# Score blocks of causal attention packed into full banks, and one value group a slot in the rotary attention

## The edit

The plan of the slots becomes two tables. In the causal layer a bank of 512 columns holds either one block or two blocks of a quad that together fill it, so that a quad has 5 slots and a sequence 20; one masking product covers both blocks of a bank. The rings keep their sizes. The value products of the first key tile are cut in halves, and ScalarE empties `misc` at the start of a slot and not at its end. In the rotary layer the table is that of before, 8 slots for a quad, but the eighth value group goes to slot 10 of its quad, where before two groups shared slot 9; `KEEP_AT` is 10 in both.

```diff
+FULL_BANKS = tuple(((i, n, 0),) for n in range(TPS) for i in range(2))
+CAUSAL_MAX = (((0, 3, 0),), ((1, 3, 0),), ((0, 2, 0), (0, 0, 3 * P)), ((1, 2, 0), (1, 0, 3 * P)),
+              ((0, 1, 0), (1, 1, 2 * P)))
+CAUSAL_EXP = (((0, 0, 0),), ((1, 0, 0),), ((0, 1, 0), (0, 3, 3 * P)), ((1, 1, 0), (1, 3, 3 * P)),
+              ((0, 2, 0), (1, 2, 2 * P)))
+
...
+        MAX_PLAN, EXP_PLAN = (CAUSAL_MAX, CAUSAL_EXP) if causal else (FULL_BANKS, FULL_BANKS)
+        PER_QUAD = len(EXP_PLAN)
+        SLOTS = QUADS * PER_QUAD
+        PROBS_AT = {(i, kb): (n, col) for n, bank in enumerate(EXP_PLAN) for i, kb, col in bank}
...
         if causal:
-            PVS = [(0, 0, T, 3), (1, P, T, 5), (2, 2 * P, T, 7), (3, 3 * P, T, 9)]
+            PVS = [(0, 0, T // 2, 3), (0, T // 2, T, 4), (1, P, T, 5), (3, 3 * P, T, 6), (2, 2 * P, T, 7)]
         else:
-            PVS = [(kb, hf * (T // 2), (hf + 1) * (T // 2), min(2 * kb + hf + 3, 9))
-                   for kb in range(TPS) for hf in range(2)]
+            PVS = [(kb, hf * (T // 2), (hf + 1) * (T // 2), 2 * kb + hf + 3) for kb in range(TPS) for hf in range(2)]
         NV = len(PVS)
-        LAST_OF = {kb: max(n for n, e in enumerate(PVS) if e[0] == kb) + 1 for kb in range(TPS)}
-        KEEP_AT = 10
-        SPLIT_AT = (6, 11)
+        READ_BY = [max(v for v, e in enumerate(PVS) if e[0] in [kb for _, kb, _ in bank]) + 1 for bank in EXP_PLAN]
+        WHOLE = [max(PROBS_AT[i, kb][0] for i in range(2)) + 1 for kb in range(TPS)]
+        MASKS = [kb for bank in EXP_PLAN for _, kb, _ in bank]
+        MASKED_BY = [max(n for n, k in enumerate(MASKS) if k == kb) + 1 for kb in range(TPS)]
+        KEEP_AT = PVS[-1][3]
+        SPLIT_AT = (4, 7)
 
...
         def exp_head(b, u, n):
...
+        if causal:
+            at = {"HT": 0, "Q": 2, "MAX": (9, 14, 18, 3), "K": 5, "HEADS": (11, 15, 19, 6), "OT": 8, "Y": 13, "V": 17}
+        else:
+            at = {"HT": 0, "Q": 4, "QS": 6, "K": 8, "KS": 10, "MAX": (12, 20, 28, 2), "HEADS": (18, 24, 30, 14),
+                  "OT": 16, "Y": 22, "V": 26}
...
                 def mask(u):
 
-                    kb = u % PER_QUAD // 2
+                    n = u % PER_QUAD
                     pool.wait_ge(exp_done, b.at(2 * SLOTS, 2 * u + 2))
-                    diagonal = probs[:, u % PER_QUAD, :, Q0[kb]:Q0[kb] + P]
-                    nc.gpsimd.affine_select(out=diagonal, in_=diagonal, compare_op=ALU.is_ge, fill=0.0, base=0,
-                                            pattern=[[0, 2], [1, P]], channel_multiplier=-1).then_inc(masked, 1)
+                    for _, kb, col in EXP_PLAN[n]:
+                        diagonal = probs[:, n, :, col:col + P]
+                        nc.gpsimd.affine_select(out=diagonal, in_=diagonal, compare_op=ALU.is_ge, fill=0.0, base=0,
+                                                pattern=[[0, 2], [1, P]], channel_multiplier=-1).then_inc(masked, 1)
...
                 kb, q0, q1, _ = PVS[v]
                 seq = lambda n, c: b.at(n, c + k * n)
                 if causal:
-                    pe.wait_ge(masked, seq(SLOTS, PER_QUAD * j + 2 * kb + 2))
+                    pe.wait_ge(masked, seq(QUADS * len(MASKS), j * len(MASKS) + MASKED_BY[kb]))
                 else:
-                    pe.wait_ge(exp_done, seq(2 * SLOTS, 2 * (PER_QUAD * j + 2 * kb + 2)))
+                    pe.wait_ge(exp_done, seq(2 * SLOTS, 2 * (PER_QUAD * j + WHOLE[kb])))
                 if v == 0:
 
                     wait_positive(pe, heads_kept, seq(QUADS, j))
                 par = (b.par + k) % 2
                 for h in range(4):
+                    n, col = PROBS_AT[h // 2, kb]
+                    col -= Q0[kb]
                     last = nc.tensor.matmul(out_bank[STRIP * h:STRIP * (h + 1), q0:q1], V[:, par, kb, 4 * j + h, :],
-                                            probs[:, 2 * kb + h // 2, h % 2, q0:q1], start=(v == 0),
+                                            probs[:, n, h % 2, col + q0:col + q1], start=(v == 0),
                                             stop=True, skip_group_check=True)
                 last.then_inc(pv_done, 1)
...
-            def max_product(b, u, g):
+            def max_product(b, u, g, entry):
 
                 to = (b.par + 1) % 2
-                j, t, i = u // PER_QUAD, u % PER_QUAD // 2, 2 * (u // PER_QUAD) + u % 2
-                return nc.tensor.matmul(max_bank[:, max_head(b, u, g) % MAX_RING, 0:W[t]], QS[64 * g:64 * g + ROWS, to, i, t * P:(t + 1) * P],
-                                        KS[64 * g:64 * g + ROWS, to, i, 0:W[t]], start=True, stop=True)
+                parity, t, col = entry
+                i = 2 * (u // PER_QUAD) + parity
+                return nc.tensor.matmul(max_bank[:, max_head(b, u, g) % MAX_RING, col:col + W[t]],
+                                        QS[64 * g:64 * g + ROWS, to, i, t * P:(t + 1) * P],
+                                        KS[64 * g:64 * g + ROWS, to, i, 0:W[t]], start=(col == 0), stop=True,
+                                        skip_group_check=(col > 0))
...
             def max_mask(b, u, g, c):
 
-                rows, at = slice(64 * g, 64 * g + 64), (u % PER_QUAD // 2) * P + 64 * c
-                return nc.tensor.matmul(max_bank[:, max_head(b, u, g) % MAX_RING, at:at + 64], mask64[rows, c, :], ident64[rows, :],
+                bank = MAX_PLAN[u % PER_QUAD]
+                first, last = (bank[0][2] // P + bank[0][1], bank[-1][2] // P + bank[-1][1])
+                blocks = max_bank[:, max_head(b, u, g) % MAX_RING, :].rearrange("p (d c q) -> p d c q", c=2, q=P // 2)
+                return nc.tensor.matmul(blocks[:, first:last + 1:max(last - first, 1), c, :],
+                                        mask64[64 * g:64 * g + 64, c, :],
+                                        ident64[64 * g:64 * g + 64, 0:len(bank), :],
                                         start=False, stop=True, skip_group_check=True)
...
-            def exp_product(b, u, n):
+            def exp_product(b, u, n, entry):
                 g = EXP_ORDER[n]
-                kb, i = u % PER_QUAD // 2, 2 * (u // PER_QUAD) + u % 2
-                return nc.tensor.matmul(exp_bank[:, exp_head(b, u, n) % EXP_RING, Q0[kb]:T],
+                parity, kb, col = entry
+                i = 2 * (u // PER_QUAD) + parity
+                return nc.tensor.matmul(exp_bank[:, exp_head(b, u, n) % EXP_RING, col:col + T - Q0[kb]],
                                         KS[64 * g:64 * g + ROWS + 1, b.par, i, kb * P:(kb + 1) * P],
                                         QS[64 * g:64 * g + ROWS + 1, b.par, i, Q0[kb]:T],
-                                        start=True, stop=True)
+                                        start=(col == 0), stop=True, skip_group_check=(col > 0))
...
                     for n in range(2):
                         if b.maxes:
                             max_free(b, u, n)
-                            last = max_product(b, u, n)
-                            if not causal:
-                                last.then_inc(max_scores, 1)
-                        if b.exp:
-                            exp_free(b, u, n)
-                            exp_product(b, u, n).then_inc(scores, 1)
+                        for k in range(len(EXP_PLAN[u % PER_QUAD])):
+                            if b.maxes:
+                                last = max_product(b, u, n, MAX_PLAN[u % PER_QUAD][k])
+                                if not causal:
+                                    last.then_inc(max_scores, 1)
+                            if b.exp:
+                                if k == 0:
+                                    exp_free(b, u, n)
+                                last = exp_product(b, u, n, EXP_PLAN[u % PER_QUAD][k])
+                                if k + 1 == len(EXP_PLAN[u % PER_QUAD]):
+                                    last.then_inc(scores, 1)
                         if b.maxes and causal:
                             max_mask(b, u, n, 0)
                             max_mask(b, u, n, 1).then_inc(max_scores, 1)
...
                 for u in range(SLOTS):
+                    turned = [(what, misc_base(b) + n) for n, (slot, what) in enumerate(misc_uses(b))
+                              if slot == u and what[0] not in ("HEADS", "Y")]
+                    if causal:
+                        for what, index in turned:
+                            misc_keep(b, what, index)
                     if b.exp:
-                        j, n, kb = u // PER_QUAD, u % PER_QUAD, u % PER_QUAD // 2
-                        wait_positive(act, pv_done, b.at(QUADS * NV, (j - 1) * NV + LAST_OF[kb]))
+                        j, n = u // PER_QUAD, u % PER_QUAD
+                        wait_positive(act, pv_done, b.at(QUADS * NV, (j - 1) * NV + READ_BY[n]))
                         for h in range(2):
                             e = exp_head(b, u, h)
                             act.wait_ge(scores, e + 1)
```

(53 more changed lines are left out.)

## What the kernel has to compute

```python
x = x + attn_a(layernorm(x))                       # layers 0 and 4
q, k, v = heads of x @ w_q, x @ w_k, x @ w_v       # 16 heads, D = 8
# layer 4: q, k = rope(q), rope(k)
scores = einsum('bhqd,bhkd->bhqk', q, k) / sqrt(8) # layer 0: -inf where k > q
out = einsum('bhqk,bhkd->bhqd', softmax(scores), v) @ w_out
```

## Baseline

| what | before |
|---|---|
| median of 3 runs | 4977.08 us (4973.33 to 4988.21) |
| the profiled execution, its time and span | 4973.77 us, span 4972.0 us |
| granted TensorE clock, mean | 0.867 |
| busy, share of the span | PE 78%, PEld 46%, DVE 62%, ACT 47%, POOL 39% |
| DMA | 194.46 MB, mean 39 GB/s |

### Profiler output for the unedited kernel

One profiled execution on the slowest core, in us unless ns is written; L12 is line 12 of the kernel. 1 busy time (PEld: TensorE's weight loads), 2 busy tenths in 40 slices (PEclk: granted clock), 3 DMA queues, 4 the chain that ended last, 5 costly groups with the idle time before them and its releaser, 6 DMA issues. The chain is left out here.

```text
span 4972.0 us, 167353 instructions
## 1 busy us (share of the span) xinstructions
PE 3872.3 (78%) x69564; PEld 2292.2 (46%) x69566; DVE 3103.5 (62%) x6959; ACT 2351.2 (47%) x5430; POOL 1924.5 (39%) x2849
## 2 busy tenths in 40 slices
PE   4888888619489999998293899999857789985555
PEld 1333333319345555565182233333346688872224
DVE  5555555334466666664345788888587556536887
ACT  1555555306245555553052477777735423324443
POOL 2444343146455555552464232323012233403441
PEclk9898988559699999998596799999977799997777
DMA  2111111342200000002122111111001211130001
GB/s 75 52 46 49 47 46 36 41 71 64 61 2 2 2 2 2 2 2 34 38 62 70 48 50 48 47 49 47 16 8 62 91 42 43 30 71 27 21 21 36
DMA packets 254932, 194.46 MB, mean 39 GB/s; under 512 B 81793, under 2 KB 223042, under 8 KB 254530
## 3 DMA queue, kind: packets, MB, share of 16 engines
q1 hardware_dynamic: 245826, 171.19, 13.0%
q0 software_dynamic: 8704, 17.91, 1.1%
HBM read 115.21 MB, written 73.28 MB: 38 GB/s over the span
## 5 line engine op out<-in xcount | busy, mean ns | idle before, releaser
L690 DVE TENSOR_REDUCE l_M<-l_max_bank 128x1 f32<-128x512 f32 (+4 forms) x1536 | 1052.8, 730 | 529.9 <-PE l_max_bank L503 363.4
L649 ACT ACTIVATE l_probs<-l_exp_bank 128x512 f32<-128x512 f32 (+3 forms) x2048 | 951.2, 520 | 555.1 <-PE l_exp_bank L519 548.6
L497 PE MATMUL l_max_bank<-l_KS,l_QS 48*128 48x512 bf16 (+3 forms) x2048 | 610.9, 370 | 81.7 <-DMA l_KS<-l_parts_dram 45.8
L519 PE MATMUL l_exp_bank<-l_QS,l_KS 49*128 49x512 bf16 (+3 forms) x2048 | 618.9, 361 | 62.3 <-ACT l_probs L649 50.0
L481 PE MATMUL l_out_bank<-l_probs,l_V 128*32 128x256 f32 (+2 forms) x6144 | 550.9, 440 | 49.5 <-ACT l_heads_out L605 47.5
L399 POOL TENSOR_SCALAR_AFFINE_SELECT l_probs<-l_probs 128x256 f32<-128x256 f32 x512 | 208.2, 407 | 525.0 <-ACT l_probs L649 522.3
L497 PEld LDWEIGHTS l_max_bank<-l_KS,l_QS 48*128 48x128 bf16 x2048 | 158.2, 96 | 394.2 <-DVE l_M L690 174.4
L519 PEld LDWEIGHTS l_exp_bank<-l_QS,l_KS 49*128 49x128 bf16 x2048 | 172.7, 95 | 224.4 <-ACT l_probs L649 202.5
L1838 DVE TENSOR_REDUCE l_M<-l_max_bank 128x4 f32<-128x512 f32 x256 | 175.7, 686 | 137.1 <-PE l_max_bank L1652 137.0
L481 PEld LDWEIGHTS l_out_bank<-l_probs,l_V 128*32 128x32 f32 x6144 | 134.2, 111 | 259.4 <-ACT l_probs L649 129.7
L438 POOL TENSOR_TENSOR l_qk<-l_qk,l_cos 128x512 f32<-128x512 f32 x32 | 40.6, 1269 | 528.9 <-ACT l_rot L623 528.8
(11 more groups left out here) (423 smaller groups left out, 10275.2 us busy)
## 6 DMA issues: line engine op xcount, KB each, us to landing
l_parts_dram<-l_parts SPq DMA_DIRECT2D x64, 384.0 KB, 2.5
l_QS<-l_parts_dram SPq DMA_DIRECT2D x128, 96.0 KB
l_KS<-l_parts_dram SPq DMA_DIRECT2D x128, 96.0 KB
l_kqv_dram<-l_in_out SPq DMA_DIRECT2D x16, 768.0 KB, 3.6
l_core_ring<-l_kqv_dram SPq DMA_DIRECT2D x48, 256.0 KB, 3.4
l_rows<-main_sorted_in SPq DMA_DIRECT2D x152, 64.5 KB, 1.8
l_QS<-l_parts_dram SPq DMA_DIRECT2D x128, 64.0 KB
l_KS<-l_parts_dram SPq DMA_DIRECT2D x128, 64.0 KB
```

Of the source, the lines that this page charges most:

```text
L497: return nc.tensor.matmul(max_bank[:, max_head(b, u, g) % MAX_RING, 0:W[t]], QS[64 * g:64 * g + ROWS, to, i, t * P:(t + 1) * P], KS[64 * g ...
L519: return nc.tensor.matmul(exp_bank[:, exp_head(b, u, n) % EXP_RING, Q0[kb]:T], KS[64 * g:64 * g + ROWS + 1, b.par, i, kb * P:(kb + 1) * P] ...
L649: nc.scalar.activation(probs[:, n, EXP_ORDER[h], Q0[kb]:T], exp_bank[:, e % EXP_RING, Q0[kb]:T], ACT.Exp, scale=float(D) ** -0.5).then_inc ...
L690: nc.vector.reduce_max(M[:, j % 2, col:col + 8 * HEADS_AT_ONCE - 7:8], max_bank[:, m % MAX_RING:m % MAX_RING + HEADS_AT_ONCE, 0:W[t]], AX. ...
```

## On the chip

The edit saved 4.7% of the run time.

| | before | after |
|---|---|---|
| median | 4976.18 us | 4746.95 us (4738.9 to 4748.34) |
| ratio | | 0.9532, 95% interval 0.9513 to 0.9551 |
| profiled execution: time, span | 4973.77, 4972.0 us | 4747.35, 4745.3 us |

A forecast was written before the change was run, and what follows sets the result against it. No causal-stage engine was taken as full; the engines wait on one another. With 140 us from causal slots and 10 from the rotary stage, 4977 - 150 gave about 4827 us, range 4750 to 4915.

The forecast's parts named there:

- TensorE waits for ScalarE to free one of two exponential banks, and full slots end it.: Causal stage: TensorE's weight loads waited 68.3 us of the 300 us read for exponentials to free the ring of two.
- Fewer hand-overs make a slot of 2.15 us, 43 us a sequence: 140 us in all.: Causal stage: 20 full slots at an estimated 2.15 us, 9 us off a sequence of about 52, times sixteen, 140 us.
- 24 fewer exponentials give back 4 us of ScalarE a sequence.: Causal stage: about 165 ns fixed cost for each exponential instruction, so 24 fewer save 4 us of ScalarE's time a sequence.
- Equal widths on the two row groups spare 3 us a sequence.: Causal stage, TensorE: longer of each paired product sums to 20,480 columns for 28,672, over 3 us at full clock.
- VectorE's work hardly moves.: Causal stage: VectorE's work stays nearly the same, as a full pair still costs 1.22 us.
- 10 us from the rotary layer.: Rotary stage: value group moved to slot 10 fills part of TensorE's output-bank waits, about 37 us over sixteen sequences; 10 counted.
- The wide slots could lose their overlap, 5000 us.: Causal slots: exponentials, products, values and projection in turn make 2.65 us a slot, 53 a sequence, about 5000 us; slower 0.08.

## Review

### Why the prediction was right in its direction and too small

The main cause of the measured gain is the packing of the causal layer's blocks into 20 equal slots for 32 uneven ones, together with the order in which ScalarE empties the shared bank. The causal layer ended 206 us earlier, of 229 us in all. The packing without the small parts of the causal change (joined exponentials and masking products, halved value products, ScalarE's order) made the kernel 121 us faster (4847 for 4968 us, the 16 us of the rotary layer included). Undoing the order alone in the full change cost 70 us (4817 for 4747 us), and the order alone in the old slots gave nothing (4977 for 4973 us).

How the packing pays is seen on TensorE. Windows from 200 to 650 us of the kernel before, of the packing without the small parts, of the full change with ScalarE's order undone, and of the kernel after; the first number behind the length is TensorE's busy time, the third from the end its clock:

```profile
200.00:650.00 450.00, 397.96 (x3781) 168.57 (x3778) 257.19 (x395) 252.68 (x676) 184.62 (x362) 0.89 0.15 48
200.00:650.00 450.00, 356.40 (x4129) 177.04 (x4129) 281.07 (x396) 269.90 (x738) 197.93 (x397) 0.92 0.17 52
200.00:650.00 450.00, 360.06 (x4144) 178.48 (x4146) 291.25 (x409) 267.71 (x528) 203.37 (x408) 0.95 0.17 54
200.00:650.00 450.00, 397.90 (x4678) 201.37 (x4677) 332.38 (x462) 300.36 (x595) 229.48 (x463) 0.96 0.19 61
```

The exponentials in these windows (562, 613, 399 and 450; 64, 64, 40 and 40 make a sequence) tell how many sequences passed. The next table is an estimate from these numbers: it takes all of TensorE's busy time to scale with the clock. The window holds none of the passes that fill and drain the pipeline, so sixteen times its difference, 179 us, is not the whole 206.

| us a sequence | in all | TensorE busy | busy, times the clock | idle |
|---|---|---|---|---|
| before | 51.2 | 45.3 | 40.3 | 5.9 |
| packing without the small parts | 47.0 | 37.2 | 34.2 | 9.8 |
| full change, ScalarE's order undone | 45.1 | 36.1 | 34.3 | 9.0 |
| after | 40.0 | 35.4 | 34.0 | 4.6 |

Of the 11.2 us that a sequence became shorter, about 6 are TensorE's work: the same products (about 430 a sequence before and with the packing alone) are, by this estimate, busy for less time in 20 slots than in 32, so they overlap better. Some 3.6 us are the higher clock, and 1.3 us less idle time. The order of ScalarE's work is worth 4.4 us of idle time a sequence, 70 us in sixteen, as measured. Why the products overlap better in the packed slots is not isolated.

- *TensorE waits for ScalarE to free one of two exponential banks, and full slots end it.* The wait went as forecast; its weight loads waited 102.5 us of the 450 between 200 and 650 us before, and 5.0 us after:

```profile
PEld l_exp_bank L519 <- ACT l_probs L649: 102.5, 261, 0.7
```

```profile
PEld l_exp_bank L550 <- ACT l_probs L690: 5.0, 23, 0.2
```

  But the time does not follow this wait. When only the maxima blocks of the old 32 slots were reordered, so that equal widths stood together, it stayed at 99.7 us and the kernel gained 83 us; with a third exponential bank (and the maxima's banks regrouped) it fell to 21.7 us and the kernel lost 68 us, at a clock of 0.71. TensorE's idle time as a whole fell by only 1.3 us a sequence.
- *Fewer hand-overs make a slot of 2.15 us, 43 us a sequence: 140 us in all.* This is the step that failed, as the term of the sum that was too small: a slot measured 1.98 us, a sequence 39.6 us, and the layer gave 206 us. No row gives the 2.15 us. Two things stood in it at nothing. One is the clock: the prediction told of 0.90 and kept it out of the sum. With products repeated on TensorE until the clock stood at 1.00, the old slots ran 56 us faster in spite of the added work; with the change it rose to 0.96 only, which is the 3.6 us a sequence above, some 58 us. The other is the order of ScalarE's work, which was in the diff and turned out to be worth 70 us in the packed slots.
- *24 fewer exponentials give back 4 us of ScalarE a sequence.* Not to the end time: with one exponential for each block put back, the packed kernel took 4756 us for 4747, at most 0.6 us a sequence.
- *Equal widths on the two row groups spare 3 us a sequence.* Not as TensorE's columns: with half of the blocks paired 384 against 128 again, the packed kernel took 4744 us for 4747. Yet equal widths in the old 32 slots gave 83 us (4894 us), with the clock at 0.94 for 0.89. Reckoned as in the table, some 2.5 of its 4.1 us a sequence are the clock and 1.2 us less idle time. That the rest comes from the even load of ScalarE and VectorE in each slot was argued and not shown.
- *VectorE's work hardly moves.* Right: 172 us for 5.75 sequences before and 221.5 us for 7.6 after, 30 and 29 us a sequence.
- *10 us from the rotary layer.* 16 us. The wait for the output bank fell from 0.58 to 0.44 us (22.7 us in 39 times, 18.2 in 41), 9 us over 64 quads, so some 7 us came from elsewhere in that layer.
- *The wide slots could lose their overlap, 5000 us.* Something like it came when ScalarE's order was undone and the shared bank held TensorE up (idle 9.0 us a sequence for 4.6), but it took 70 us and not the gain. No row gives its 2.65 us a slot.

The Trainium skill's page "TensorE: Matmul & The Clock Gate" (section "A second HAM failure mode: psum-queue depth-cycling") tells of a kernel whose clock went back and forth because TensorE kept pausing briefly while it cycled through PSUM banks. This case agrees in part: the clock before was 0.89 with no wait for exponentials longer than 0.7 us, and 1.00 once products were added ahead of those pauses. But with a third exponential bank these pauses were fewer (21.7 us for 102.5) and the clock lower, 0.71; the cause of that is open.

### What to carry to other kernels

Where several engines pass small banks round, as here, try fewer and equal slots first (121 us), and then look at every other thing that shares one buffer in those slots. With fewer slots its uses move together, and it paid here that the engine that empties it does so ahead of its long work (70 us). A long wait in the profile is not yet a price: divide each engine's busy and idle time by the work that passed, before and after. A granted clock below 1.00 in the stretch that a change touches belongs into the sum as a term of its own; repeating a harmless product in TensorE's pauses gives a first measure of it.

### What the runs showed of the hardware that was not expected

Adding work to TensorE made a kernel faster (4912 for 4968 us), and taking away most of its waits for exponentials with a third bank, the maxima's banks regrouped with it, made one slower (5045 for 4977 us, clock 0.71). The clock fell to its lower level, 1.2 of 2.4 GHz, in stretches in which TensorE was busy most of the time. Three windows of the kernel before, the second following on the first:

```profile
320.00:325.00 5.00, 4.18 (x45) 1.40 (x38) 2.32 (x5) 3.22 (x8) 3.32 (x7) 1.00 0.00 0
325.00:330.00 5.00, 4.76 (x36) 1.61 (x40) 2.23 (x4) 2.73 (x9) 2.86 (x6) 0.66 0.23 82
...
480.00:485.00 5.00, 5.00 (x33) 1.99 (x29) 1.92 (x2) 1.45 (x5) 3.35 (x6) 0.50 0.22 79
```

In the first TensorE counts as busy for 4.18 of 5 us, with waits of up to 0.57 us for ScalarE by the timeline; in the second its mean clock is 0.66, so it spent part of the window at either level. In the third it is 0.50, the lower level throughout, and TensorE is busy all the time.

VectorE's layer norm in the causal layer takes twice as long after the change. Lines by form from 300 to 600 us, before and after:

```profile
L669 DVE TENSOR_SCALAR l_hn<-main_X,main_stats 128x128 f32<-128x128 f32 x24 | 7.2, 363 | 0.0
```

```profile
L710 DVE TENSOR_SCALAR l_hn<-main_X,main_stats 128x128 f32<-128x128 f32 x28 | 18.1, 704 | 0.0
```

It now stands in the slots in which GpSimd splits the keys; in one sequence read from the timeline, four of them take 2.74 us while GpSimd masks, casts and subtracts. In the kernel before four of them took 1.20 us, just after GpSimd had finished its last subtraction. The Trainium skill's page "SBUF — State Buffer" (section "SBUF: two separate sides") says that GpSimd and, for instructions of some kinds, VectorE share a pair of ports that one instruction holds for its whole length. The longer time agrees with that, but no run here moved the two apart, and none shows of which kind this instruction is.
